# A non-local layer and a graph layer on eight images: the two layers of neighbouring images run one query group apart

**Trace summary.** One profiled execution on the slowest core, in us unless ns is written; L12 is line 12 of the kernel. 1 busy time (PEld: TensorE's weight loads), 2 busy tenths in 40 slices (PEclk: granted clock), 3 DMA queues, 4 the chain that ended last, 5 costly groups with the idle time before them and its releaser, 6 DMA issues. The chain is left out here.

```text
span 5750.4 us, 169870 instructions
## 1 busy us (share of the span) xinstructions
PE 5158.9 (90%) x54528; PEld 3044.0 (53%) x54528; DVE 4722.0 (82%) x8029; ACT 3459.2 (60%) x5185; POOL 3241.2 (56%) x2782
## 2 busy tenths in 40 slices
PE   5877999889997899979999799997999969998899
PEld 2433555545555455544555455563555636555466
DVE  7877888788886888868888688886888868887676
ACT  4555666656666566665666656665666756666455
POOL 3444666556665566655666556664666646666333
PEclk8886999979998799988999789996999969999799
DMA  0000000000000000000000000000000000000000
GB/s 20 6 10 1 4 5 5 9 1 6 4 5 9 1 6 5 5 7 1 6 5 6 7 4 4 5 7 6 4 5 5 8 2 2 2 2 3 3 3 4
DMA packets 16819, 29.11 MB, mean 5 GB/s; under 512 B 3600, under 2 KB 4304, under 8 KB 16592
## 3 DMA queue, kind: packets, MB, share of 16 engines
q1 hardware_dynamic: 16592, 25.85, 1.7%
HBM read 17.45 MB, written 8.39 MB: 4 GB/s over the span
## 5 line engine op out<-in xcount | busy, mean ns | idle before, releaser
L802 POOL TENSOR_TENSOR w_rest<-w_exp 128x512 f16<-128x512 f32 x2440 | 2826.7, 1171 | 2021.5 <-ACT w_exp L666 1940.4
L986 DVE TENSOR_REDUCE max_part<-row_ps 128x1 f32<-128x512 f32 (+1 forms) x3840 | 2581.2, 684 | 592.5 <-PE row_ps L362 330.5
L666 ACT ACTIVATE w_exp<-col_ps,scales 128x512 f32<-128x512 f32 x2048 | 1408.0, 687 | 1146.9 <-PE col_ps L386 1139.8
L416 PE MATMUL acc_ps<-v,w_exp 128*128 128x65 f16 (+2 forms) x14336 | 1722.8, 207 | 198.0 <-POOL w_rest L802 118.9
L666 ACT ACTIVATE w_exp<-col_ps,scales_now 128x512 f32<-128x512 f32 x2048 | 1406.0, 687 | 655.4 <-PE col_ps L382 652.8
L416 PE MATMUL acc_ps<-v,w_rest 128*128 128x65 f16 (+2 forms) x14336 | 1709.4, 207 | 0.0
L416 PEld LDWEIGHTS acc_ps<-v,w_exp 128*128 128x128 bf16 x14336 | 1231.2, 99 | 842.1 <-DVE w_rest L1020 197.9
L1020 DVE TENSOR_TENSOR w_rest<-w_exp 128x512 f16<-128x512 f32 x1656 | 1384.8, 841 | 175.0 <-ACT w_exp L666 174.5
L416 PEld LDWEIGHTS acc_ps<-v,w_rest 128*128 128x128 f16 x14336 | 1198.1, 99 | 382.6 <-issue 11.8
L361 PE MATMUL row_ps<-k1a,q1a 128*128 128x512 f16 (+1 forms) x1920 | 760.6, 396 | 86.0 <-DVE max_part L986 72.5
L358 PE MATMUL row_ps<-k,q 96*128 96x512 f16 (+1 forms) x1920 | 770.8, 402 | 53.4 <-DVE neg_max L991 22.7
(11 more groups left out here) (167 smaller groups left out, 5362.2 us busy)
## 6 DMA issues: line engine op xcount, KB each, us to landing
x_sb<-x_dram SPq DMA_DIRECT2D x128, 128.0 KB, 2.6
out_dram<-out_sb SPq DMA_DIRECT2D x64, 128.0 KB, 2.3
w_stat<-wstat_dram SPq DMA_DIRECT2D x1, 192.0 KB, 2.4
w_proj<-weights_dram SPq DMA_DIRECT2D x1, 144.0 KB, 2.7
bank<-bank_dram SPq DMA_DIRECT2D x1, 128.0 KB, 2.1
g_bias<-g_bias_dram SPq DMA_DIRECT2D x1, 64.0 KB, 2.1
ident<-ident_dram SPq DMA_DIRECT2D x1, 64.0 KB, 2.2
w_out<-out_w_dram SPq DMA_DIRECT2D x1, 32.0 KB, 2.2
```

What stands on the lines that cost most here:

```text
L416: mm = pe.matmul(at, part, values, start=False, stop=last, skip_group_check=True)
L666: act.activation(w_exp[layer][:, c % PER, :], col_bank_of(b, layer, c), ACT.Exp, scale=by).then_inc(exp_ready[layer], 1)
L802: pool.tensor_tensor(w_rest[layer][:, c, :], w_exp[layer][:, c, :], upper(exp_upper[layer], c, 0, GROUP), ALU.subtract).then_inc(split_p[l ...
L986: v.tensor_reduce(max_part[layer][:, i, bass.ds(kt, 1)], row_bank_of(b, layer, i, spare), AX_X, ALU.max)\
```

**Old kernel.**

| what | value |
|---|---|
| time, median of 3 runs | 5748.77 us (5748.12 to 5752.35) |
| span of the profiled execution | 5750.4 us |
| TensorE matmul busy | 5158.9 us (90%) |
| TensorE weight load busy | 3044.0 us (53%) |
| VectorE busy | 4722.0 us (82%) |
| ScalarE busy | 3459.2 us (60%) |
| GpSimd busy | 3241.2 us (56%) |
| HBM traffic | 4 GB/s over the span |

**Task.**

```python
# x: (8, 64, 64, 64), per image 64 channels x 4096 pixels
# layer 0 (non-local)
f = einsum('bcn,bcm->bnm', theta_x, phi_x)          # 4096 x 4096 per image, 32 channels
y = einsum('bnm,bcm->bcn', softmax(f), g_x)
f1 = einsum('bcn,ck->bnk', phi_x, mb)               # a memory bank of 256 columns
y1 = einsum('bnk,ck->bcn', softmax(f1 * scale), mb)
x = conv1x1(y, W_w, W_b) + x + conv1x1(y1, Wz1_w, Wz1_b)
# layer 1 (graph)
g_x = xf.transpose(0, 2, 1)                         # 4096 x 64
f = einsum('bic,bcj->bij', g_x, xf)                 # 4096 x 4096 per image, 64 channels
y = einsum('bij,bjc->bic', softmax(f), einsum('bnc,cd->bnd', g_x, weight))
out = y.transpose(0, 2, 1) + x
```

**Change tried.** The graph layer of image b is now one query group ahead of the non-local layer of image b+1. A round has four kinds of slot. `first_slot` runs group 0 of the graph layer with the operand build and the first row tiles of the next image's non-local layer beside it. Seven `pair_slot`s run graph group s with non-local group s-1. `last_slot` runs non-local group 7 with the operand build and first row tiles of that image's graph layer beside it. `between` holds what can't start sooner: the last output tile of the non-local layer, the last key tile of the graph layer, and the first three tiles of the next image's build. In the two slots with one layer the layer keeps one row bank and one column bank. GpSimd takes three chunks of four there, for whichever layer runs. Two of the four copies that ScalarE made of an output tile go to VectorE (`x1_copies`). Semaphores of splits are now one per chunk, and all loops over images, groups and key tiles are unrolled. The functions `step` and `end_step` do for one layer what `steps` and `last_steps` did for those that were live. Below, in this order: TensorE, ScalarE, GpSimd, VectorE.

```diff
...
+            def pair_slot(b, e, s):
+                for kt in range(NK - 1):
+                    for c in range(PER):
+                        step(1, b, s, kt, c, False)
+                        step(0, e, s - 1, kt, c, False)
+                        if (kt, c) == (1, 3):
+                            turn_rows(1, b, s - 1, group_no(e, max(s - 2, 0)) + 1)
+                        if (kt, c) == (2, 1) and s > 1:
+                            turn_rows(0, e, s - 2, group_no(b, s - 1) + 2)
+                        if (kt, c) == (3, 1) and s > 1:
+                            project_out(e, s - 2)
+                for layer, k in PAIR_END:
+                    if layer == 1:
+                        end_step(1, b, s, k, False, lambda: turn_maxima_1(b, s + 1, group_no(e, s)))
+                    else:
+                        end_step(0, e, s - 1, k, False,
+                                 lambda: turn_maxima_0(e, s, group_no(b, min(s + 2, NG))))
...
+            def last_slot(b, e):
+                def beside(kt, c):
+                    if 2 <= kt:
+                        if c == 0:
+                            keys1_wait(e, kt - 2)
+                        row_tile(e, 1, 0, kt - 2, c, True)
+                        if c == 3:
+                            project_values(1, e, kt - 2)
+                g = NG - 1
+                for kt in range(NK - 1):
+                    for c in range(PER):
+                        beside(kt, c)
+                        step(0, e, g, kt, c, False)
+                        if b is not None and (kt, c) == (1, 3):
+                            turn_rows(1, b, g, group_no(e, g - 1) + 1)
+                        if (kt, c) == (2, 1):
+                            turn_rows(0, e, g - 1, group_no(e, 0) + 1)
+                        if (kt, c) == (3, 1):
+                            project_out(e, g - 1)
+                for _, k in SOLO_END[0]:
+                    if k < PER:
+                        beside(NK - 1, k)
+                    end_step(0, e, g, k, False, None)
...
+            def between(b, e, two_rows):
+                first_rows(1, b, NK - 2, two_rows)
+                if e is not None:
+                    project_image(e, 0)
+                project_values(1, b, NK - 2)
+                turn_rows(0, b, NG - 1, group_no(b, 0) + 1)
+                if e is not None:
+                    project_image(e, 1)
+                project_out(b, NG - 1)
+                if e is not None:
+                    project_values(0, e, 0)
+                    first_rows(0, e, 0)
+                first_rows(1, b, NK - 1, two_rows)
+                project_values(1, b, NK - 1)
+                if e is not None:
+                    project_image(e, 2)
+                for k in range(PER):
+                    first_end(1, b, k, two_rows, lambda: turn_maxima_1(b, 0, group_no(b + 1, 0)))
+                    if e is not None and k == 0:
+                        project_values(0, e, 1)
+                        first_rows(0, e, 1)
+                if e is not None:
+                    project_image(e, 3)
+                    project_values(0, e, 2)
...
+            def first_slot(b, e):
+                for kt in range(NK - 1):
+                    for c in range(PER):
+                        step(1, b, 0, kt, c, False)
+                        if c == 0 and kt < 4:
+                            project_image(e, kt + 4)
+                        if c == 1 and kt < 5:
+                            project_values(0, e, kt + 3)
+                        if kt < 6:
+                            if c == 0:
+                                keys0_wait(e, kt + 2)
+                            row_tile(e, 0, 0, kt + 2, c)
+                for layer, k in PAIR_END:
+                    if layer == 1:
+                        end_step(1, b, 0, k, False, lambda: turn_maxima_1(b, 1, group_no(e, 0)))
+                    else:
+                        first_end(0, e, k, False, lambda: turn_maxima_0(e, 0, group_no(b, 2)))
...
-            round_of([(0, 0)])
-            with pe.Fori(0, B - 1) as b:
-                round_of([(1, b), (0, b + 1)])
-            round_of([(1, B - 1)])
+            fill_alone(0)
+            for g in range(NG - 1):
+                solo_slot(0, 0, g)
+            last_slot(None, 0)
+            for b in range(B - 1):
+                between(b, b + 1, False)
+                first_slot(b, b + 1)
+                for s in range(1, NG):
+                    pair_slot(b, b + 1, s)
+                last_slot(b, b + 1)
+            between(B - 1, None, True)
+            for g in range(NG):
+                solo_slot(1, B - 1, g)
+            turn_rows(1, B - 1, NG - 1, group_no(B, 0) + 1)
...
+            def last_slot(e):
+                g = NG - 1
+                by = scales_now[:, SCALES - 7:SCALES - 6]
+                def beside(kt, c):
+                    if c == 0 and kt < NK - 1:
+                        x1_hi(e, kt, by)
+                    if c == 1 and kt >= 3:
+                        values32(e, kt - 3)
+                for kt in range(NK - 1):
+                    for c in range(PER):
+                        beside(kt, c)
+                        exp_tile(e, 0, g, kt * PER + c + 2)
+                for _, k in SOLO_END[0]:
+                    if k < PER:
+                        beside(NK - 1, k)
+                    end_step(0, e, g, k)
...
+            def first_slot(b, e):
+                for kt in range(NK - 1):
+                    for c in range(PER):
+                        if c == 0 and kt < 3:
+                            image_hi(e, kt + 5)
+                        if c >= 2 and kt < 4:
+                            stack_hi(e, kt + 4, c - 2)
+                        exp_tile(b, 1, 0, kt * PER + c + 2)
+                for n, (layer, k) in enumerate(PAIR_END):
+                    if n == len(PAIR_END) - 1:
+                        take_sums(b, 1, 0)
+                    if layer == 1:
+                        end_step(1, b, 0, k)
+                    else:
+                        first_end(0, e, k)
...
+            def last_slot(b, e):
+                g = NG - 1
+                for kt in range(NK):
+                    if kt == 0 and b is not None:
+                        pool.wait_ge(bank_split_ready[0], group_no(e, g))
+                        clear_max_rows(b, g)
+                        pool.wait_ge(q1b_cleared, group_no(b, g) + NG + 1)
+                    for c in POOL_CHUNKS["edge"][0]:
+                        split(e, 0, g, kt, c)
+                    pool.wait_ge(split_ready[0][3], group_no(e, g) * NK + kt + 1)
+                    if kt < NK - 1:
+                        x1_lo(e, kt)
+                        pool.wait_ge(x1_lo_ready, group_no(e, kt) + 2)
+                    if kt == NK - 2:
+                        peak_over_partitions(e + 1)
+                        pool.wait_ge(peak_all_ready, e + 2)
+                split_bank(e, g)
+                pool.wait_ge(bank_split_ready[0], group_no(e, g) + 1)
...
+            def first_slot(b, e):
+                for kt in range(NK):
+                    if kt < 5:
+                        if kt > 0:
+                            pool.wait_ge(split_ready[1][3], group_no(b, 0) * NK + kt)
+                        stack0_lo(e, kt + 3)
+                        pool.wait_ge(stack0_ready, group_no(e, kt + 3) + 2)
+                    for c in POOL_CHUNKS["edge"][1]:
+                        split(b, 1, 0, kt, c)
...
+            def last_slot(b, e):
+                def beside(kt, c):
+                    if 2 <= kt:
+                        row_max(e, 1, 0, kt - 2, c, True)
+                    if kt >= 1 and c == 0:
+                        x1_copies(e, kt - 1)
+                    if kt >= 3 and c == 1:
+                        values(e, 1, kt - 3)
+                g = NG - 1
+                for kt in range(NK - 1):
+                    for c in range(PER):
+                        beside(kt, c)
+                        step(0, e, g, kt, c, False, "edge")
+                        if (kt, c) == (0, 1):
+                            if b is not None:
+                                normalise(b, 1, g)
+                            take_scales1(e)
+                        if (kt, c) == (1, 1):
+                            normalise(e, 0, g - 1)
+                        if b is not None and (kt, c) == (2, 0):
+                            take_rows(b, 1, g)
+                        if (kt, c) == (3, 0):
+                            take_rows(e, 0, g - 1)
+                        if (kt, c) == (3, 3):
+                            add_image(e, g - 1)
+                        if (kt, c) == (5, 0):
+                            peak_of_next_last(e + 1)
+                        if (kt, c) == (5, 2):
+                            peak_of_next(e + 1, g - 1)
+                            image_peak(e + 1)
+                for _, k in SOLO_END[0]:
+                    if k < PER:
```

(247 more changed lines are left out.)

783 lines of the change are left out of this document (355 added, 428 removed).

**Estimate beforehand.** TensorE was taken to bound mid-round; a round of 457 + 64 + 61 + 70 + 30 = 682 us against 697 gains 15 in each of seven, 105, plus 6 at the ends: 5637 us, range 5530 to 5740.

**After the run.** The kernel now needs 1.3% more time.

The change makes the kernel slower: 5827.64 us (5824.74 to 5833.52) against 5750.56 us for the kernel before, a ratio of 1.0133, with a 95% interval of 1.0119 to 1.0147.

The account below looks back on a forecast made before the run.

Parts of the forecast that it names:

- The stretch between the passes: Between two passes of a round: the dependent chain that remains there was put at 30 us.
- The graph layer's first group: Group running alone: 33.4 us of VectorE work in 45, plus 24 row maxima and other build work, about 61 us.
- The non-local layer's last group: Last slot, set by GpSimd: splits, build subtractions, the scales' 14 us and 11 us of handing over, 70 us.
- The stall behind the scales: In the non-local layer's last group: the image scales stay where they were and cost 14 us.
- The pair groups: Middle of a round, both layers running, TensorE-bound: six groups stay at 76.2 us each.
- the seventh: Seventh pair group of a round: drops the graph layer's next row tiles and takes 64 us.
- Unrolling: Unrolled loops over the whole kernel: nothing was counted for them.
- The ends: Outside the seven rounds: last build 69 to about 30 us, opening image's last group 37 to about 70; gain 6.
- The way to the other side that was named: Single-layer groups: TensorE at lower clock, ScalarE and GpSimd queues blocking; round 716, kernel about 5880 us; slower given 0.18.

**Why the prediction was wrong.**

The forecast was 5637 us, 5530 to 5740, with a gain of 15 us in each of seven rounds; measured were 5827.6, and a loss of 18.5 us a round. The main cause is the order of work between the passes. With that order altered and nothing else, by letting the two layers' row tiles take turns and putting the dependent chain first, the changed kernel took 5733 us: 95 us less than the 5828 of the change, and 0.39% below the kernel before. The slowdown of 77 us is smaller than that one term.

- **The stretch between the passes was put at 30 us as a bare dependent chain. This is the step that failed.** It took 46.3 us, and the 16 us too many, in seven rounds, are 114 us. The forecast had priced what the chain needs, not what stands in the queues with it: bursts of four row tiles of one layer on one row bank, 1.39 and 1.82 us a tile where the maximum takes 0.69, and a normalised output that waited 5.7 us behind row tiles and projections. In the kernel before, the build's row tiles took turns on four banks, and eight maxima took 5.1 us; in the change they took 11.2. Alternating the tiles brought the stretch to 37.4 us and the kernel to 5762.5; putting the chain first as well brought 32.7 us and 5733.1. So 30 us was nearly the right price for another order of the same work. The Trainium skill says in "PSUM — Partial Sum Buffer", section "Engine vs sequencer instructions", that VectorE's queue is strictly first in, first out and that matmuls start in program order; the trace agrees, with the 5.7 us that fell to 0.1 by order alone.
- **The graph layer's first group was put at 61 us, by VectorE's work.** It took 68.3. By the trace, VectorE was the wrong engine: a solo graph group before had TensorE busy for 44.5 of 45 us, so whatever TensorE does for the build comes on top. A key tile with build beside it takes 8.96 us with TensorE busy for 8.0 at full clock, and the first key tile 15.3 us at 0.65 of the clock. No run tested this term. These are the two windows:

```profile
1219.70:1235.00 15.30, 12.08 (x67) 5.94 (x66) 7.85 (x12) 7.35 (x11) 5.71 (x6) 0.65 0.00 1
1244.26:1253.22 8.96, 8.00 (x74) 4.46 (x72) 7.53 (x14) 5.79 (x10) 5.71 (x5) 1.00 0.00 0
```

- **The non-local layer's last group was put at 70 us, by GpSimd's work.** It took 78.3 in the round shown and 76.7 in the mean of the seven. The stall behind the scales was nearly as forecast (14 us; 16.4 measured), but GpSimd's share of the rest was overrated: with one split of three per key tile given to VectorE, the group fell to 73.9 us in the mean and the kernel from 5828 to 5808 us, though GpSimd was busy 5 us less in it. What does pace it is open. ScalarE waits for column tiles for 35.1 of the slot's 79 us, the 16.4 behind the scales included, with one column bank for the layer; a second bank was not tried.
- **The pair groups were right**: most took 75.8 us between GpSimd's splits for the memory bank, where 76.2 was forecast. For the seventh, 64 was forecast; it took 61.8 between these splits and 68.0 in its window of the trace. Unrolling, for which nothing was counted, did no visible harm: what the larger of the two instruction queues fetched by DMA rose from 2.79 to 7.05 MB, and the pair group did not grow.
- **The ends were forecast to give 6 us and gave 48.** Between GpSimd's splits for the memory bank, the opening image's last group grew from 46.4 to 73.3 us, 27 where 33 was forecast. From the last image's last such split to its graph layer's first exponential, 73.0 us became 26.4, 47 less where 39 was forecast. The other 29 us had not been counted at all: 10.5 up to the first exponential, 10.6 in the opening image's other groups, 8.2 in the last image's graph groups, together 49 by these marks. The last image's stretch, which has no other image's build in it and two row banks for its layer, took 20.9 us by ScalarE's timeline where 30 were forecast:

```profile
5463.90 0.50 ACT L753 ACTIVATE acc_sb<-acc_ps 128x392 f32<-128x392 f32 x1 [2.80 <-PE acc_ps L409]
...
5484.84 0.69 ACT L728 ACTIVATE w_exp<-col_ps,scales 128x512 f32<-128x512 f32 x1 [2.13 <-PE col_ps L371]
```

- **The way to the other side that was named had the direction, but only part of the cause.** It was TensorE at its lower clock in the single-layer groups with ScalarE and GpSimd holding each other up, at 716 us a round and 5880 in all. The clock was indeed 0.69 of full in the last group. That the round came out at 715.7 is luck: 85 us for the last group was 7 to 8 too many, 40 for the stretch 6 too few. The largest term that an experiment took away was TensorE and VectorE holding each other up on one row bank: 65 us, which another order in the same two queues undid without any change in work.

**What to carry to other kernels.**

When a build phase is spread over other phases, first look at what its own order gave, here turns between two layers on four banks. Then price what remains of it by its queues, not by its chain: list for each in-order engine what stands in front of each link, and for each PSUM bank whether consecutive tiles fall into it. Tiles of two streams that have a bank each should alternate; in bursts, each stream is a ping-pong of two idle engines. And when work is moved beside a phase, add it up on the engine that is already full there: a row with 44.5 of 45 us busy leaves no room, whatever the other engines have free.

**What the runs showed of the hardware.**

Some VectorE instructions took far longer beside GpSimd's. These are VectorE's and GpSimd's timelines of the same microseconds in the changed kernel, and VectorE's same two operations a little later:

```profile
1190.24 0.29 DVE L1312 COPY q1a<-k1a 64x512 f16<-64x512 f16 x1 [1.40 <-ACT x_full L818]
1190.45 1.24 DVE L1313 COPY q1b<-k1a 64x512 f16<-64x512 f16 x1
...
1191.98 0.85 DVE L1164 CAST v<-v 128x128 f16<-128x128 f32 x1
...
1194.16 1.57 DVE L1305 SCALAR_TENSOR_TENSOR x<-x_sb,scales_next,x 64x512 f16<-64x512 f32 x1
...
1221.36 0.75 DVE L1305 SCALAR_TENSOR_TENSOR x<-x_sb,scales_next,x 64x512 f16<-64x512 f32 x1
...
1223.84 0.23 DVE L1164 CAST v<-v 128x128 f16<-128x128 f32 x1
```

```profile
1190.35 1.19 POOL L962 TENSOR_TENSOR k1b<-x_full,k1a 64x512 f16<-64x512 f32 x1 [3.25 <-ACT x_full L818]
1191.60 1.15 POOL L963 TENSOR_TENSOR q1a<-x_full,k1a 64x512 f16<-64x512 f32 x1
1192.83 1.15 POOL L970 TENSOR_TENSOR q<-full,q 32x512 f16<-32x512 f32 x1
1194.03 1.15 POOL L973 TENSOR_TENSOR k<-full,k 32x512 f16<-32x512 f32 x1
```

The second of two equal copies took 1.24 us after 0.29 for the first, the cast 0.85 where it later takes 0.23, the subtraction 1.57 where it takes 0.75 with GpSimd idle. Each of the three slow ones started while a GpSimd instruction ran, and ended 0.1 to 0.6 us after that one. The row maxima, which read PSUM, kept their mean (684 ns before, 685 after). The Trainium skill states in "SBUF — State Buffer", section "Who interferes with whom", that VectorE and GpSimd share a port pair as an exclusive lock, for copies and casts in their two-port modes and for instructions with two SBUF inputs, and that reductions are spared on this chip. The trace agrees for the copy, the cast and the subtraction, and nothing in it speaks against the last. GpSimd seems to pay too: with one more split per key tile on VectorE in the last group, GpSimd's splits there took 1.38 us in place of 1.18 in the round read. No run isolated what this costs the kernel.
